# VectorE writes the top-k mask, ScalarE's order is changed, and the threshold search takes a ninth rank

**Profile.** How to read it: one execution, slowest core, us unless ns; L and a number is a source line. 1 busy time by engine, 2 the same in 40 slices (tenths; PEclk the granted TensorE clock), 3 DMA queues, 4 the chain that set the end, 5 groups by cost and what they waited for, 6 DMA issues and landing times.

```text
span 3872.1 us, 34819 instructions
## 1 busy us (share of the span) xinstructions
PE 2315.0 (60%) x10182; PEld 1329.5 (34%) x10182; DVE 2245.1 (58%) x8918; ACT 1712.3 (44%) x2399; POOL 1674.8 (43%) x554
## 2 busy tenths in 40 slices
PE   5885445455556666336666675766660467673598
PEld 3553222233323333113333333333330234342365
DVE  3245776666665666775555555655579556451444
ACT  1212334444445555225555556555540555654221
POOL 0000233434455455235566557666640666757000
PEclk9896667777777878668787887888885788786799
DMA  1000000000000000000000000000000000000100
GB/s 46 1 1 1 1 1 1 1 1 1 1 1 1 1 1 1 0 1 1 1 1 1 1 1 1 1 1 1 1 1 0 1 1 1 1 1 1 38 1 11
DMA packets 15487, 12.02 MB, mean 3 GB/s; under 512 B 6892, under 2 KB 13686, under 8 KB 15222
## 3 DMA queue, kind: packets, MB, share of 16 engines
q1 hardware_dynamic: 11184, 6.82, 0.7%
q10 hardware_dynamic: 4038, 2.37, 0.2%
HBM read 8.14 MB, written 1.05 MB: 2 GB/s over the span
## 4 chain that ended last, share of the span: by engine, by line
DVE 35%; POOL 31%; PE 14%; issue 9%; ACT 8%; DVEq 3%; ACTq 0%; POOLq 0%
POOL F L425 26%; DVE W L1159 6%; POOL R L432 5%; DVE W L1160 4%; DVE r L1176 4%; DVE cand L1137 3%; PE bank L939 3%; DVE r L1208 3%; ACT R L566 3%; DVEq L1212 2%; ACT R L573 2%; DVE Pm L1221 2%; ACT R L558 2%; PE bank L947 2%; PE bank L857 1%
## 5 line engine op out<-in xcount | busy, mean ns | idle before, releaser
L425 POOL TENSOR_SCALAR F<-R,thr 128x144 bf16<-128x144 f32 (+15 forms) x256 | 1022.4, 3994 | 1246.8 <-DVEq L1171 1217.7
L841 PE MATMUL bank<-ident,R 128*128 128x128 f32 x2176 | 552.2, 327 | 1289.0 <-ACT R L573 1289.0
L432 POOL TENSOR_TENSOR R<-R 128x144 f32<-128x144 f32 (+15 forms) x256 | 647.2, 2528 | 655.3 <-ACT R L566 650.3
L841 PEld LDWEIGHTS bank<-ident,R 128*128 128x128 f32 x2176 | 356.5, 164 | 1540.7 <-issue 790.0
L857 PE MATMUL bank<-WP,Y 128*128 128x512 f32 x1088 | 667.6, 701 | 79.8 <-ACT WP L580 77.9
L573 ACT ACTIVATE R<-R,negm 128x144 f32<-128x144 f32 (+15 forms) x256 | 310.2, 1213 | 882.7 <-POOL F L425 882.0
L1137 DVE MAX8 cand<-R 128x8 f32<-128x12 f32 (+15 forms) x4096 | 558.7, 222 | 31.8 <-ACT R L543 13.0
L1176 DVE MAX8 r<-R 128x8 f32<-128x144 f32 (+15 forms) x256 | 334.0, 1306 | 404.6 <-POOL R L432 404.6
L825 PE MATMUL bank<-hT,qT 128*128 128x512 f32 (+3 forms) x1280 | 519.3, 540 | 28.9 <-ACT R L539 15.3
L842 PE MATMUL bank<-nidentb,F 128*128 128x128 bf16 x2176 | 484.3, 247 | 0.0
L543 ACT ACTIVATE R<-bank 128x1024 f32<-128x1024 f32 (+7 forms) x384 | 290.5, 774 | 379.2 <-PE bank L825 221.2
(11 more groups left out here) (219 smaller groups left out, 2287.4 us busy)
## 6 DMA issues: line engine op xcount, KB each, us to landing
R<-in_L_attn_Wkv ACTq DMA_DIRECT2D x2, 512.0 KB, 8.1
R<-in_L_ffn_gate_w SPq DMA_DIRECT2D x1, 1024.0 KB, 6.8
R<-in_L_ffn_up_w SPq DMA_DIRECT2D x1, 1024.0 KB, 9.4
out<-X SPq DMA_DIRECT2D x1, 1024.0 KB, 5.1
R<-in_L_attn_Wq ACTq DMA_DIRECT2D x1, 512.0 KB, 6.5
WP<-in_L_attn_Wo ACTq DMA_DIRECT2D x1, 512.0 KB, 10.9
R<-in_L_ffn_wi SPq DMA_DIRECT2D x1, 256.0 KB
R<-in_L_ffn_wo SPq DMA_DIRECT2D x1, 256.0 KB
```

The lines of the kernel that those rows point to most:

```text
L425: pool.tensor_scalar(F[:, i, 0:n], S[:, k % NS, i, 0:n], thr[:, k % 2, i:i + 1], 4.0, ALU.is_lt, ALU.mult).then_inc(s_lose, 1)
L432: pool.tensor_tensor(A[:, u % 2, 0:n], S[:, p % NS, i, 0:n], A[:, u % 2, 0:n], ALU.subtract) .then_inc(s_below, 1)
L841: pe.transpose(to[:, P * i:P * i + P], S[:, k % NS, i, blk], ident[:, :])
```

**Starting point.**

- median of 3 runs: 3874.56 us (3874.14 to 3875.96)
- profiled execution, its own time: 3873.98 us
- its span: 3872.1 us
- granted TensorE clock, mean: 0.778
- busy: PE, DVE, ACT, POOL: 2315.0, 2245.1, 1712.3, 1674.8 us
- chain that ended last: DVE 35%, POOL 31%, PE 14%, issue 9%, ACT 8%
- mask line in that chain: POOL F L425 26%
- MAX8 of the exact search, L1208: 64 (32 for one search)

**Reference program.**

```python
dots = jnp.einsum('bhid,bhjd->bhij', q, k) * SCALE
dots = jnp.einsum('bhij,hk->bkij', dots, pre_proj)
causal = jnp.triu(jnp.ones((n, j), bool), j - n + 1)
dots = jnp.where(causal, NEG_INF, dots)
topk_vals = jax.lax.top_k(dots, K)[0]          # K = 64
thresh = topk_vals[..., -1:]
dots = jnp.where(dots < thresh, NEG_INF, dots)
attn = jax.nn.softmax(dots, axis=-1)
out = jnp.einsum('bhij,bhjd->bhid', attn, v)
out = out.transpose(0, 2, 1, 3).reshape(b, n, H * DH)
return out @ Wo + bo
```

**Patch.** VectorE writes the mask F at the end of `threshold`, in place of GpSimd, after waiting for the turns of the group before; GpSimd keeps only the subtractions. ScalarE takes all four exponentials of group p - 1 at once, then three turns, then the counts of group p with one turn after each, then the rest; scores are copied two groups ahead, at the end. The memory weights move to directly behind the merges. A ninth place, rank 0, holds the cut itself: it is chosen where exactly 64 scores lie above the cut. The tie test now looks at the largest score at or below the cut, where it looked at the second largest.

```diff
-            for p in range(NG + 1):
-                if p >= 1:
-                    k = p - 1
...
-                    for i in range(GU):
-                        pool.tensor_scalar(F[:, i, 0:n], S[:, k % NS, i, 0:n], thr[:, k % 2, i:i + 1], 4.0, ALU.is_lt,
-                                           ALU.mult).then_inc(s_lose, 1)
...
+            for k in range(NG):
+                n = wide(k // 4)
+                for i in range(GU):
+                    u = GU * k + i
+                    pool.wait_ge(s_over, u + 1)
+                    pool.tensor_tensor(A[:, u % 2, 0:n], S[:, k % NS, i, 0:n], A[:, u % 2, 0:n], ALU.subtract)\
+                        .then_inc(s_below, 1)
...
             drain_scores(0)
+            drain_scores(1)
             for p in range(NG + 1):
-                if p + 1 < NG:
-                    drain_scores(p + 1)
+                turns = list(range((p - 1) // 4 + 1)) if p >= 1 else []
                 if p >= 1:
-                    exponent(p - 1, 0)
-                    exponent(p - 1, 1)
+                    for i in range(GU):
+                        exponent(p - 1, i)
+                    for j in turns[0:3]:
+                        drain_turn(p - 1, j)
                 if p < NG:
-                    count_above(p, 0)
-                    excess(p, 0)
+                    for i in range(GU):
+                        count_above(p, i)
+                        excess(p, i)
+                        for j in turns[3 + i:4 + i]:
+                            drain_turn(p - 1, j)
...
                 if p >= 1:
+                    for j in turns[7 if p < NG else 3:]:
+                        drain_turn(p - 1, j)
                     drain_rest(p - 1)
+                if p + 2 < NG:
+                    drain_scores(p + 2)
...
-                dve.max(r8[:, i, :], A[:, u % 2, 0:wide(k // 4)]).then_inc(s_eight, 1)
+                dve.max(r9[:, i, 1:9], A[:, u % 2, 0:wide(k // 4)]).then_inc(s_eight, 1)
...
                 dve.wait_ge(s_cnt, GU * k + GU)
+                mark(dve.tensor_scalar(r9[:, :, 0], cutb[:, k % 2, :], -1.0 / BIG_, None, ALU.mult))
                 dve.wait_ge(s_eight, GU * k + GU)
...
-                mark(dve.scalar_tensor_tensor(out=tie[:, :], in0=r8[:, :, 1], scalar=-BIG_, in1=cutb[:, k % 2, :],
+                mark(dve.scalar_tensor_tensor(out=tie[:, :], in0=r9[:, :, 1], scalar=-BIG_, in1=cutb[:, k % 2, :],
...
-                dve.sem_inc(s_thr, 1)
+                for i in range(GU):
+                    if i == 0 and k:
+
+                        dve.wait_ge(s_tfill, turned(k - 1))
+                    dve.tensor_scalar(F[:, i, 0:n], S[:, k % NS, i, 0:n], thr[:, i:i + 1], 4.0, ALU.is_lt, ALU.mult)\
+                        .then_inc(s_lose, 1)
...
                 if p < NG:
                     pivots(p)
+                if 1 <= p <= NG:
+                    memory_weights(p - 1)
                 if p + 1 < NG:
                     chunks(p + 1, 0)
...
-                if 1 <= p <= NG:
-                    memory_weights(p - 1)
```

More of the change, by code:

```diff
@@ L30 @@
 CUT = 56
-CONSTS = 3 + 2 * E0 + 9
+CONSTS = 4 + 2 * E0 + 9
 GU = 4
@@ L186, in build @@
         W16 = sb("W16", [P, 2, 8 * CH * GU], F16)
-        r8 = sb("r8", [P, GU, 8])
-        hit = sb("hit", [P, GU, 8])
-        place = sb("place", [P, 8])
+        r9 = sb("r9", [P, GU, 9])
+        hit = sb("hit", [P, GU, 9])
+        place = sb("place", [P, 9])
         top = sb("top", [P, GU])
@@ L196, in build @@
         idx = sb("idx", [P, GU])
-        thr = sb("thr", [P, 2, GU])
+        thr = sb("thr", [P, GU])
         tie = sb("tie", [P, GU])
@@ L315, in build @@
         s_eight = sem("s_eight")
-        s_thr = sem("s_thr")
         s_lose = sem("s_lose")
@@ L383, in _ @@
             pool.memset(full[:, 1:2], 0.0).then_inc(s_pool, 1)
+            pool.memset(place[:, 0:1], 0.0).then_inc(s_const, 1)
             for n in range(E0):
                 pool.memset(rank8[:, :, n:n + 1], float(E0 - n)).then_inc(s_const, 1)
-                pool.memset(place[:, n:n + 1], float(n + 1)).then_inc(s_const, 1)
+                pool.memset(place[:, n + 1:n + 2], float(n + 1)).then_inc(s_const, 1)
             pool.wait_ge(s_pool, 7)
@@ L402, in _ @@
             pool.wait_ge(s_pool, 10)
-            pool.wait_ge(s_const, 3 + 2 * E0 + 4)
+            pool.wait_ge(s_const, 4 + 2 * E0 + 4)
             pool.affine_select(out=b3, in_=b3, compare_op=ALU.is_ge, fill=0.0, base=7,
@@ L592, in _ @@
             drain_scores(0)
+            drain_scores(1)
             for p in range(NG + 1):
-                if p + 1 < NG:
-                    drain_scores(p + 1)
+                turns = list(range((p - 1) // 4 + 1)) if p >= 1 else []
                 if p >= 1:
-                    exponent(p - 1, 0)
-                    exponent(p - 1, 1)
+                    for i in range(GU):
+                        exponent(p - 1, i)
+                    for j in turns[0:3]:
+                        drain_turn(p - 1, j)
                 if p < NG:
-                    count_above(p, 0)
-                    excess(p, 0)
-                if p >= 1:
[L603 to L614, removed]
+                    for i in range(GU):
[3 more added lines that the diff above has]
+                            drain_turn(p - 1, j)
+                if p >= 1:
+                    for j in turns[7 if p < NG else 3:]:
+                        drain_turn(p - 1, j)
                     drain_rest(p - 1)
+                if p + 2 < NG:
+                    drain_scores(p + 2)
             def fdrain(name, dst, func=ACT.Copy, **kw):
@@ L1180, in threshold @@
                 n = wide(t)
-                th = thr[:, k % 2, :]
+                th = thr[:, :]
                 dve.wait_ge(s_cnt, GU * k + GU)
+                mark(dve.tensor_scalar(r9[:, :, 0], cutb[:, k % 2, :], -1.0 / BIG_, None, ALU.mult))
                 dve.wait_ge(s_eight, GU * k + GU)
                 link(dve.tensor_scalar(idx[:, :], cnt[:, k % 2, :], -0.5, TOPK - n / 2 + 0.25, ALU.mult, ALU.add))
-                mark(dve.scalar_tensor_tensor(out=tie[:, :], in0=r8[:, :, 1], scalar=-BIG_, in1=cutb[:, k % 2, :],
+                mark(dve.scalar_tensor_tensor(out=tie[:, :], in0=r9[:, :, 1], scalar=-BIG_, in1=cutb[:, k % 2, :],
                                               op0=ALU.mult, op1=ALU.is_le))
                 link(dve.tensor_scalar(idx[:, :], idx[:, :], HALF, -HALF, ALU.add, ALU.add))
-                link(dve.tensor_tensor(hit[:, :, :], place[:, :].unsqueeze(1).to_broadcast([P, GU, 8]), bc(idx[:, :], 8),
+                link(dve.tensor_tensor(hit[:, :, :], place[:, :].unsqueeze(1).to_broadcast([P, GU, 9]), bc(idx[:, :], 9),
                                        ALU.is_equal))
-                link(dve.tensor_tensor(hit[:, :, :], hit[:, :, :], r8[:, :, :], ALU.mult))
+                link(dve.tensor_tensor(hit[:, :, :], hit[:, :, :], r9[:, :, :], ALU.mult))
                 link(dve.tensor_reduce(th, hit[:, :, :], AX.X, ALU.add))
@@ L1205, in threshold @@
                     for i in range(GU):
-                        s_, a_, m_ = S[:, k % NS, i, 0:n], A[:, 0, 0:n], r8[:, i, :]
+                        s_, a_, m_ = S[:, k % NS, i, 0:n], A[:, 0, 0:n], r9[:, i, 1:9]
                         for r in range(8):
@@ L1212, in threshold @@
                                 dve.drain()
-                        dve.tensor_copy(thr[:, k % 2, i:i + 1], m_[:, 7:8])
+                        dve.tensor_copy(thr[:, i:i + 1], m_[:, 7:8])
                         dve.drain()
-                dve.sem_inc(s_thr, 1)
+                for i in range(GU):
[3 more added lines that the diff above has]
+                        .then_inc(s_lose, 1)
             def memory_weights(k):
```

**After the run.** Faster: a run takes 6.1% less time than it did.

The changed kernel takes 3636.44 us, median of 3 runs (3636.41 to 3641.83), against 3874.56 us: a ratio of 0.9389, 95% interval 0.9368 to 0.9411, faster by 238 us. The profiled execution took 3636.41 us, its span is 3634.5 us and the mean granted TensorE clock 0.809.

The account below looks back on a forecast made before the run. The prediction took a loop of merges, GpSimd's mask and subtractions, and threshold as the bound, with TensorE limiting wide groups. 3874.6 - 450 (loop) - 125 (exact searches) = 3300 us, range 3120 to 3560.

Parts of the forecast that it names:

- The loop through GpSimd set the pace: In 64 attention groups no engine is full; merges, GpSimd's mask (16.0 us a group) and subtractions, threshold, next merges set the pace.
- at most 1.3 us, 334 us in all: The mask on VectorE: at most 1.3 us a row block, up to 5.2 us per group, 334 us in all.
- 450 us from the loop: Moving the mask off GpSimd shortens the attention's loop by about 7 us a group over 64 groups, 450 us.
- half of VectorE's 15.6 us of idle time a group: Of VectorE's 15.6 us idle per group, half was expected to go to the mask and new waits.
- Seven microseconds in each of 64 groups: Group times in three stretches fall from 37.5, 54.5 and 67.5 us to 32, 46 and 60, about 7 us each.
- TensorE sets the limit there: In the wide groups TensorE sets the limit: busy 47.6 of 67.5 us; such a group was estimated at 60 us.
- 125 us from fewer exact searches: Rank 0 serves rows with exactly 64 scores above the cut, saving about one and a half exact searches, 125 us.
- its way to slower: Mask waits for TensorE and delays merges, early score copies delay exponentials, the tie test adds a search: about 3960 us, chance 0.05.
- The other new waits it feared: New waits in the attention groups: subtractions behind the counts, turns on TensorE, score copies ahead of the exponentials; no separate size.

**Why the prediction was right in direction and wrong in size.**

The measured cause in one line: moving the mask from GpSimd to VectorE is worth about 404 us by itself (with rank 0 in place, which removed no search), and the rest of the change gives about 167 us of that back, some 80 by the new order of ScalarE with the early memory weights and some 87 by the sharper tie test. Of four kernels with the mask on VectorE and the old tie test, which differ in two things only, ScalarE's order and the place of the memory weights (early is directly behind the merges, late is the old place behind three quarters of the list maxima), the times in us were:

```
                         memory weights late   memory weights early
ScalarE, old order            3466.64               3874.68
ScalarE, new order            3543.33               3545.68   (with the sharper tie test: 3636.44)
```

The kernel before took 3870.5 us beside the mask's move alone.

- **The loop through GpSimd set the pace: right.** The prediction took the mask's 16.0 us a group on GpSimd as part of the loop that sets the pace, between the merges and the subtractions. With the move alone the kernel went from 3870.5 to 3466.64 us, ratio 0.8958 (0.8943 to 0.8973). The mask itself costs 186.1 us on VectorE, 790 ns a block; the prediction allowed at most 1.3 us, 334 us in all.
- **450 us from the loop: near for the move alone, too much for the change.** This term came to 326 us (3871.4 to 3545.68 us with the old tie test). The prediction booked ScalarE's new order and the early memory weights as part of one gain. The runs show that the early memory weights spoil the move unless the order changes too: with the old order they take all of it back (3874.68 us). At t = 10 (t is a group's number divided by 4, so that wide groups have a high t) VectorE then waited 10.04 us for the last exponential ahead of the list maxima, and ScalarE 10.22 us at the third count for what VectorE does after them. The new order breaks that chain, but in that group it starts the first count 9.9 us after the cut in place of 3.9, and with it the kernel is 77 to 79 us slower than with the mask's move alone. With the mask left on GpSimd the new order took 4226.76 us, 9% over the kernel before. The prediction also expected half of VectorE's 15.6 us of idle time a group to be used up by the mask and new waits. The mask and its waits took 5.0 us a group in the changed kernel (186.1 + 134.7 us), but 9.2 us of the old waits stayed (354.4 + 235.9 us).
- **Seven microseconds in each of 64 groups: wrong.** The estimate was read from three windows and spread over all groups: 5.5, 8.5 and 7.5 us less in the narrow, middle and wide one. On the same groups before and after, t = 4 and 5 went from 38.2 to 32.8 us, 5.4 less as forecast; t = 11 from 57.3 to 51.4, 5.9 less; t = 15 from 69.7 to 68.8, 0.9 less; and at t = 0, where no window lay, from 23.7 to 24.1. So the wide end missed by the most. The prediction said that TensorE sets the limit there. With the mask's move alone the groups of t = 15 took 62.4 us on average, and the last step at t = 12 took 52.2 us in place of 58.4, so it is the order, not TensorE alone, that keeps the wide groups long in the change.
- **125 us from fewer exact searches: the wrong sign, the step that cost the most.** The prediction guessed that the two searches came from rows with exactly 64 scores above the cut, which rank 0 serves. Neither search went: with rank 0 in place both stayed, at n = 1168 and 1808, so each has some other cause, alone or besides. The sharper tie test added a third, at n = 1424. With the old test that search went and the time fell from 3636.44 to 3545.68 us, 0.9389 to 0.9164, some 87 us. From -125 to +87 is 212 us of the 336 us between the forecast of 3300 and the result; the loop's 450 that came to 326 is the other 124. The prediction had counted the stricter test as a small deduction, and named an added search only in its way to slower.
- **The other new waits it feared: small or not new.** VectorE's wait for TensorE's turns before the mask is 44.4 us, plus 9.6 us for the memory turn, in the whole changed kernel. Its wait for the subtractions behind the counts fell, from 404.6 to 354.4 us. The score copies stand ahead of the exponentials in both orders: "two groups ahead, at the end" of one round is the same place in ScalarE's queue as the start of the next.

The sum by the runs is 3874.6 - 404 + 80 + 87 = 3638 us, against 3636.44 measured. The three terms are differences between neighbouring runs, so that they add up is no further evidence.

Left open: the move does two things at once, it takes the mask to the faster engine and drops its wait for the next group's cut (1217.7 us of GpSimd's idle time before), and no run did one without the other. Why the two old searches run (more than 64 or fewer than 56 scores above the cut, or a tie) was not tried, nor the mask's move without rank 0. That late counts are what the new order costs is read from timelines, on average over 47 groups; no run moved the counts alone. TensorE's products with the values took 740 ns on average with the new order and 701 ns with the mask's move alone, at the same mean granted clock of 0.82; whether that is a part of the cost or only follows from the order is not shown.

**What to carry to other kernels.**

When work leaves the engine that sets the pace, check each in-order queue for an operation that waits on the freed chain: one small operation placed early on VectorE (0.2 to 0.8 us) cost 408 us here with ScalarE's old order (3466.64 to 3874.68 us), because all 64 list maxima of the next group stood behind it, where 16 did at its old place. With ScalarE's new order the same placement cost 2 us. Time the parts of a bundled change one by one; here the core alone was faster than the whole. A branch that is taken two or three times in a run is priced per time taken, and whether a test makes it rarer is a matter of the data, not of the code.

**What the runs showed of the hardware.**

The mask is one input, two operations and a bf16 result. GpSimd took 768 ns at n = 144 and 7245 ns at n = 2064, (7245 - 768) / 1920 = 3.37 ns per column; VectorE 290 and 1291 ns, 0.52 ns per column. GpSimd's two-input subtraction of the same length is cheaper than its mask: 488 and 4567 ns, 2.12 ns per column. The mask's groups by form, before and after:

```profile
L425 POOL TENSOR_SCALAR F<-R,thr 128x2064 bf16<-128x2064 f32 x16 | 115.9, 7245 | 63.8 <-DVEq L1171 50.9 <-issue 11.8
...
L425 POOL TENSOR_SCALAR F<-R,thr 128x144 bf16<-128x144 f32 x16 | 12.3, 768 | 62.6 <-DVEq L1171 61.5
```

```profile
L1203 DVE TENSOR_SCALAR F<-R,thr 128x2064 bf16<-128x2064 f32 x16 | 19.6, 1291 | 21.8 <-PE bank L825 21.8
...
L1203 DVE TENSOR_SCALAR F<-R,thr 128x144 bf16<-128x144 f32 x16 | 3.6, 290 | 7.3 <-issue 7.3
```

The Trainium skill, page "VectorE: DVE Perf Modes", section "Mode 2×_2P — use both read ports for one tensor", says that an fp32 operation with one tensor input can give two results a cycle. The trace is in line with it: 0.52 ns per column for the mask, against (2310 - 302) / 1920 = 1.05 ns for the maximum of eight on rows of the same lengths.

The memory weights, 64 columns, took 1431 ns on average before, where GpSimd worked beside them, 617 ns with the mask's move alone, and 225 ns in the changed kernel, where they run before GpSimd's subtractions. Beside a subtraction their end follows the subtraction's end: in the kernel before, 61 of the 64 overlapped a subtraction, and 59 of these ended 80 to 87 ns after that subtraction's end; with the mask's move alone, all 39 that overlapped one ended 77 to 85 ns after it, and the 25 that did not took 206 ns on average. The Trainium skill, page "GPSIMD Engine Reference", section "Specifications", says that GpSimd shares its memory interfaces with VectorE, with contention where a VectorE operation reads two inputs, as this one does; the durations agree with it.
